# First layer of a graph network: rows of x gathered raw and normalised in the ring, with other gather bookkeeping

**Profiler page.** How to read it: one execution, slowest core, us unless ns; L and a number is a source line. 1 busy time by engine, 2 the same in 40 slices (tenths; PEclk the granted TensorE clock), 3 DMA queues, 4 the chain that set the end, 5 groups by cost and what they waited for, 6 DMA issues and landing times.

```text
span 4025.5 us, 58212 instructions
## 1 busy us (share of the span) xinstructions
PE 3056.8 (76%) x12631; PEld 2308.1 (57%) x12631; DVE 868.5 (22%) x1278; ACT 428.3 (11%) x1119; POOL 2917.3 (72%) x3092
## 2 busy tenths in 40 slices
PE   1776767777677777767768998899886778777777
PEld 1555555555455555555556676667664666665665
DVE  5221112112111121112112222222221222222221
ACT  3000000000000000000011111111111111111111
POOL 3777777777677777777767777777746777777775
PEclk6888888888788788888888999999987888988888
DMA  7433433433444343433334444444433443343442
GB/s 197 115 114 114 115 114 113 115 114 114 112 115 115 114 114 114 115 114 114 112 105 127 129 129 128 126 129 129 127 89 96 115 115 113 114 114 115 114 115 84
DMA packets 226544, 470.72 MB, mean 117 GB/s; under 512 B 65667, under 2 KB 127254, under 8 KB 226202
## 3 DMA queue, kind: packets, MB, share of 16 engines
q0 software_dynamic: 147648, 403.37, 35.1%
q10 hardware_dynamic: 50298, 41.55, 3.5%
q1 hardware_dynamic: 28256, 22.01, 2.1%
HBM read 428.29 MB, written 38.40 MB: 116 GB/s over the span
## 4 chain that ended last, share of the span: by engine, by line
POOL 70%; issue 23%; PE 4%; DMA 1%; ACT 1%; DVE 1%; ACTq 0%; POOLq 0%; SPq 0%; DVEq 0%
POOL ring L597 70%; PE ps L1035 2%; DMA ring<-h_dram,idx 1%; ACT Hs L655 0%; PE pB L343 0%; PE pD L367 0%; DMA onehot<-in_edge_type_dram 0%; PE pC L358 0%; PE pD L368 0%; DVE tT L765 0%; DMA h_dram<-Hs 0%; PE pA L336 0%; PE pB L344 0%; PE pB L376 0%; ACTq L623 0%
## 5 line engine op out<-in xcount | busy, mean ns | idle before, releaser
L1035 PE MATMUL ps<-ring,onehot 128*125 x7200 | 2091.8, 438 | 900.7 <-DMA ring<-h_dram,idx 621.2
L597 POOL DMA_INDIRECT ring<-h_dram,idx x2307 | 2185.9, 947 | 795.4 <-issue 758.8
L1035 PEld LDWEIGHTS ps<-ring,onehot 128*125 128x125 f32 x7200 | 1464.6, 216 | 1356.9 <-issue 1133.3
L597 POOL DMA_INDIRECT ring<-msg_dram,idx x769 | 728.8, 948 | 282.5 <-issue 234.1
L861 DVE SCALAR_TENSOR_TENSOR onehot<-dstf,bound,pI 128x2250 f32<-128x2250 f32 x200 | 511.5, 2558 | 41.8 <-issue 41.8
L399 ACT COPY tT<-pA 128x500 f32<-128x500 f32 (+1 forms) x200 | 104.7, 523 | 2489.8 <-PE pA L336 2488.9
L452 DVE TENSOR_SCALAR aggn<-ps,rdeg 125x256 f32<-125x256 f32 x150 | 72.5, 484 | 846.7 <-PE ps L1035 844.9
L458 DVE SCALAR_TENSOR_TENSOR Hs<-pB,Hs 125x256 f32<-125x256 f32 x100 | 42.4, 424 | 694.7 <-PE pB L344 694.7
L343 PE MATMUL pB<-wl,tT 128*125 128x256 f32 x600 | 183.0, 434 | 3.4 <-ACT tT L399 3.4
L343 PE MATMUL pB<-wr,tT 128*125 128x256 f32 x600 | 177.5, 424 | 0.0
L343 PEld LDWEIGHTS pB<-wl,tT 128*125 128x125 f32 x600 | 131.1, 219 | 30.0 <-issue 4.0
(11 more groups left out here) (131 smaller groups left out, 1230.1 us busy)
## 6 DMA issues: line engine op xcount, KB each, us to landing
ring<-h_dram SPq DMA_DIRECT2D x4992, 1.0 KB
ring<-h_dram,idx POOLq DMA_INDIRECT x2307, 2.8
ring<-msg_dram SPq DMA_DIRECT2D x1664, 1.0 KB
ring<-msg_dram,idx POOLq DMA_INDIRECT x769, 2.7
h_dram<-Hs ACTq DMA_DIRECT2D x100, 112.0 KB
msg_dram<-scr ACTq DMA_DIRECT2D x50, 224.0 KB
xt<-in_x_dram ACTq DMA_DIRECT2D x50, 125.0 KB
Hs<-in_x_dram SPq DMA_DIRECT2D x10, 560.0 KB
```

The lines of the kernel that those rows point to most:

```text
L597: g.indirect_dma_start(ring[:, (c % R) * W:(c % R) * W + D], None, table, bass.IndirectOffsetOnAxis(idx[:, c:c + 1], 0))\
L1035: i = pe.matmul(ps[q][0:TN, 0:n], onehot[:, q, j, :], ring[:, bass.ds(offs[j], n)], start=(j == 0), stop=(j == J - 1))
```

**Old kernel.**

| | before |
|---|---|
| median of 3 runs | 4030.16 us |
| profiled execution, its own time | 4027.65 us |
| span of its profile | 4025.5 us |
| busy: PE / DVE / ACT / POOL | 3056.8 / 868.5 / 428.3 / 2917.3 us |
| first gather starts, first layer's window of tiles | 62.8 us, to about 1044 us |
| chain that ended last: POOL, issue, PE | 70%, 23%, 4% |
| PE clock granted from 105 to 1040 us | 0.84 of full speed |

**Computes.**

```python
h = jnp.maximum(_layernorm(x, axis=-1), 0.0)
h = h.at[0].set(mask_embed)
for i in range(3):
    agg = segment_sum(h[src], dst, num_segments=N) / deg
    z = agg @ Wl[i] + b[i] + h @ Wr[i]
    z = (z - rmean[i]) * rsqrt(rvar[i] + EPS) * gamma[i] + beta[i]
    if i != 2: z = relu(z)
    h = z + h
x = x + h
msgs = relu(relu(hx @ W[rel].T + b[rel]) @ W[rel].T + b[rel])[src]   # hx: relu of layernorm(x)
x = x + mlp(gates(segment_sum(msgs, dst)))
```

**Modification.** The first layer (L = 0) gathers rows of x itself. Each unit of 4 gathered chunks (or one row chunk) is normalised in its ring slots: statistics and scales on VectorE, root and ReLU on ScalarE, and TensorE's first-layer products wait for `s_lnc` instead of the gather. A second extra column marks edges from node 0, which get the mask embedding by a correction of the sum. The tables of x in `Hs` are normalised in the first ten tiles. The first 64 gathers start as soon as the indices are there. A gather semaphore covers 2 chunks instead of 8. SyncE's offsets are in bytes, and it fetches every 44th chunk (17 instead of 13; in the first layer GpSimd takes the first of them).

```diff
-W = D + 1
+W = D + 2
...
-GRP = 8
+GRP = 2
...
-ROWS_EVERY = 58
+ROWS_EVERY = 44
...
+LU = 4
...
+UNITS = []
+for c0 in range(0, CHUNKS, LU):
+    UNITS.append((c0, [c for c in range(c0, min(c0 + LU, CHUNKS)) if c not in ROW_CHUNKS]))
+    UNITS += [(c, [c]) for c in range(c0, min(c0 + LU, CHUNKS)) if c in ROW_CHUNKS]
+
+
+def units_to(c):
+    return max(u + 1 for u, (_, cs) in enumerate(UNITS) if min(cs) <= c)
+
+
+def units_of(t):
+    first, last = (units_to(min(s_high(i) + J - 1, CHUNKS - 1)) if i >= 0 else 0 for i in (t - 1, t))
+    return range(first, last)
...
@@ SyncE @@
-                sp.wait_ge(s_h0, 32 * STEPS)
...
-                    table, nodes = (H[L], N) if L < LAYERS else (MSG, 2 * N)
-                    flat = table.rearrange("(a n) d -> a (n d)", a=1)
+                    table, nodes = ((x, H[1], H[2])[L], N) if L < LAYERS else (MSG, 2 * N)
+                    flat = table.rearrange("(a n) d -> a (n d)", a=1).bitcast(U8)
...
-                                sp.dma_start(ring[p0 + u:p0 + u + 1, at:at + D], flat[:, bass.ds(rows[u], D)])\
+                                sp.dma_start(ring[p0 + u:p0 + u + 1, at:at + D].bitcast(U8),
+                                             flat[:, bass.ds(rows[u], 4 * D)])\
                                     .then_inc(s_row[m % ROW_SEMS], 16)
...
@@ GpSimd @@
             g.wait_ge(s_idx0, 2)
-            g.wait_ge(s_h0, 32 * STEPS)
+            for c in range(R):
+                if c not in by_rows(0):
+                    gather(c, x, idx0)
...
@@ ScalarE @@
+            def unit_root(u):
+                a.wait_ge(s_uv, u + 1)
+                ready(a, s_lnc, u - 1)
+                a.activation(usc[:, u % 2, 0, :], umv[:, u % 2, :, 1], ACT.Sqrt, bias=eps_col[:, :]).then_inc(s_usq, 1)
+
+            def unit_rows(u):
+                c0, cs = UNITS[u]
+                a.wait_ge(s_ur, u + 1)
+                for c in cs:
+                    rows = ring[:, slot(c) * W:slot(c) * W + D]
+                    i = a.activation(rows, rows, ACT.Relu, bias=usc[:, u % 2, 1, c - c0:c - c0 + 1],
+                                     scale=usc[:, u % 2, 0, c - c0:c - c0 + 1])
+                i.then_inc(s_lnc, 1)
...
+                        if L == 0:
+                            if t + 1 < STEPS:
+                                norm_rows(t + 1)
+                            if t + 1 < TILES:
+                                units(units_of(t + 1))
+                            if t > 0:
+                                a.wait_ge(s_new, k)
+                                store_rows(a, H[1], Hs[:, (t - 1) * D:t * D], t - 1, s_st[(t - 1) % 2])
...
                         ready(a, s_z, k - 1)
                         act_turned(a, L, k, q)
...
@@ VectorE @@
+                def unit_stats(u):
+                    nonlocal un
+                    c0, cs = UNITS[u]
+                    for c in cs:
+                        if c in ROW_CHUNKS and c not in by_rows(0):
+                            v.wait_ge(s_first, 16)
+                        elif c in ROW_CHUNKS:
+                            m = ROW_CHUNKS.index(c)
+                            v.wait_ge(s_row[m % ROW_SEMS], row_count(0, m))
+                        else:
+                            v.wait_ge(s_rows[rows_sem(c)], rows_count(0, c))
+                        v.bn_stats(ust[:, u % 2, c - c0, :], ring[:, slot(c) * W:slot(c) * W + D]).then_inc(s_un, 1)
+                        un += 1
+                    v.wait_ge(s_un, un)
+                    for c in cs:
+                        i = v.bn_aggr(umv[:, u % 2, c - c0, :], ust[:, u % 2, c - c0, :])
+                    i.then_inc(s_uv, 1)
+
+                def unit_scales(u):
+                    nonlocal un
+                    c0, cs = UNITS[u]
+                    n = len(cs) if cs[0] in ROW_CHUNKS else min(LU, CHUNKS - c0)
+                    root, shift = usc[:, u % 2, 0, 0:n], usc[:, u % 2, 1, 0:n]
+                    marks = slots[:, slot(cs[0]) if n == 1 else c0 % R:, D + 1][:, 0:n]
+                    v.tensor_scalar(marks, idx0[:, c0:c0 + n], 0, None, ALU.is_equal).then_inc(s_un, 1)
+                    un += 1
+                    v.wait_ge(s_usq, u + 1)
+                    ready(v, s_lnc, u - 1)
+                    v.reciprocal(root, root).then_inc(s_un, 1)
+                    v.wait_ge(s_un, un + 1)
+                    v.scalar_tensor_tensor(root, idx0[:, c0:c0 + n], 0.0, root, ALU.is_gt, ALU.mult).then_inc(s_un, 1)
+                    v.wait_ge(s_un, un + 2)
+                    v.scalar_tensor_tensor(shift, umv[:, u % 2, 0:n, 0], -1.0, root, ALU.mult, ALU.mult)\
+                        .then_inc(s_ur, 1)
+                    un += 2
+
+                def units(us):
+                    for u in us:
+                        if u == us[0]:
+                            unit_stats(u)
+                        if u + 1 in us:
+                            unit_stats(u + 1)
+                        unit_scales(u)
...
-                        dve_aggn(v, L, t, q, ps[q][0:TN, 0:D], ps[q][0:TN, D:W])
+                        if L == 0:
+                            dve_degree(v, t, ps[q][0:TN, D:D + 1])
+                            v.tensor_copy(stat[0:TN, q, 0:1], ps[q][0:TN, D + 1:W]).then_inc(s_cnt0, 1)
+                            v.wait_ge(s_cnt0, t * 2 + 1)
+                            v.scalar_tensor_tensor(ps[q][0:TN, 0:D], maskb, stat[0:TN, q, 0:1], ps[q][0:TN, 0:D],
+                                                   ALU.mult, ALU.add).then_inc(s_cnt0, 1)
+                            v.wait_ge(s_cnt0, t * 2 + 2)
+                        dve_aggn(v, L, t, q, ps[q][0:TN, 0:D])
                         if k + 2 < (LAYERS + 1) * TILES:
                             hot(k + 2)
+                        if L == 0 and t + 1 < STEPS:
+                            norm_rows(t + 1)
+                        if L == 0 and t + 1 < TILES:
+                            units(units_of(t + 1))
                         if L < LAYERS - 1:
                             dve_new(v, k, t)
...
@@ TensorE @@
-                            pe.wait_ge(s_rows[rows_sem(c)], rows_count(L, c))
                             landed = len([r for r in ROW_CHUNKS if r <= c])
-                            if landed > waited:
+                            if L == 0:
+                                pe.wait_ge(s_lnc, units_to(c))
+                            else:
+                                pe.wait_ge(s_rows[rows_sem(c)], rows_count(L, c))
+                            if L > 0 and landed > waited:
...
```

More of the change, by code:

```diff
@@ L8 @@
 I32 = mybir.dt.int32
+U8 = mybir.dt.uint8
 ALU = mybir.AluOpType
@@ L83, in row_slot, with slot, by_rows @@
     return R + m % (RPAD - R)
+def slot(c):
+    return row_slot(ROW_CHUNKS.index(c)) if c in ROW_CHUNKS else c % R
+def by_rows(L):
+    return ROW_CHUNKS[1:] if L == 0 else ROW_CHUNKS
 def row_count(L, m):
-    mine = [i for i in range(NRC) if i % ROW_SEMS == m % ROW_SEMS]
-    return 16 * P * (L * len(mine) + mine.index(m) + 1)
+    whole = [(i, r) for i in range(L + 1) for r in range(NRC) if r % ROW_SEMS == m % ROW_SEMS]
+    return sum(16 * P for i, r in whole if ROW_CHUNKS[r] in by_rows(i) and (i, r) <= (L, m))
+UNITS = []
[7 more added lines that the diff above has]
+    return range(first, last)
 def last_reader(c):
@@ L147, in gnn @@
         idx_st = sb("idx_st", [P, FG], I32)
+        ust = sb("ust", [P, 2, LU, 6])
+        umv = sb("umv", [P, 2, LU, 2])
+        usc = sb("usc", [P, 2, 2, LU])
         sidx = sb("sidx", [NRC, 2, P], I32)
-        ln_flat = tT[0:TN, :, :, :].rearrange("p q k n -> p (q k n)")
-        lns = ln_flat[:, 0:6 * TILES].rearrange("p (t k) -> p t k", k=6)
-        lnm = ln_flat[:, 6 * TILES:9 * TILES].rearrange("p (t k) -> p t k", k=3)
+        lns = sb("lns", [TN, XB, 6])
+        lnm = sb("lnm", [TN, XB, 3])
         scr = sb("scr", [P, 3840])
@@ L168, in gnn @@
         ot = cut(1750, 2 * D).rearrange("p (q d) -> p q d", q=2)
-        bn = cut(0, 2 * LAYERS * D).rearrange("p (k d) -> p k d", k=2)
-        bnrow = scr[0:1, 1536:1536 + 3 * LAYERS * D].rearrange("p (k d) -> p k d", k=3)
+        bn = wih[:, :, :].rearrange("p k n -> p (k n)")[:, 0:2 * LAYERS * D].rearrange("p (k d) -> p k d", k=2)
+        bnrow = scr[0:1, 0:2 * LAYERS * D].rearrange("p (k d) -> p k d", k=2)
+        maskb = xt[0:TN, 1, :]
         hot_flat = onehot[:, :, :, :].rearrange("p q j n -> p (q j n)")
@@ L182, in gnn @@
         ef_dst, ef_src = edge_block(3), edge_block(4)
-        ef_msg = cut(0, CP).rearrange("p (j e) -> p j e", e=P)
-        junk = cut(CP, BLOCKS * (P - 1)).rearrange("p (j e) -> p j e", e=P - 1)
+        e_late = (STEPS - 2) * XB * D
+        junk = Hs[:, e_late:e_late + BLOCKS * (P - 1)].rearrange("p (j e) -> p j e", e=P - 1)
+        ef_msg = Hs[:, e_late + XB * D:e_late + XB * D + CP].rearrange("p (j e) -> p j e", e=P)
         before = cut(2 * CP, TILES * BLOCKS).rearrange("p (t j) -> p t j", j=BLOCKS)
@@ L190, in gnn @@
```

(181 more changed lines are left out.)

**Predicted.** It took a serial loop of VectorE, ScalarE and TensorE to bound the first layer. Loop +390, first tiles' normalising +25, earlier start -30 and fewer gathers -15 sum to +370 us: 4400 us, range 4260 to 4560.

**After the run.** The edit cost 8.8% of the run time.

| | before | after |
|---|---|---|
| median of the runs | 4030.53 us (4 runs) | 4385.89 us (4 runs) |
| ratio, 95% interval | | 1.0881 (1.0862 to 1.0900) |
| span of the profile | 4025.5 us | 4378.9 us |
| busy: PE / DVE / ACT / POOL | 3056.8 / 868.5 / 428.3 / 2917.3 us | 3167.4 / 1341.6 / 879.3 / 2909.6 us |
| first gather; first sum of the first layer | 62.8; 100.6 us | 12.8; 68.0 us |

The kernel became 8.8% slower. The table divides it up: 33 us less up to the first sum, 411 us more over the 49 tiles (1348.5 against 937.7), 2 us more from the last sum to the next pass (10.6 against 8.3), and 27 us less from there to the end (2951.8 against 2978.9). That makes +353 us, the difference of the two spans.

A forecast was written before the change was run, and what follows sets the result against it.

The forecast's parts named there:

- a serial loop: First layer, from one tile's sum to the next: about 27.5 us a tile, 8 above the gathers' pace, +390 us.
- the first tiles' extra work: First layer: the first nine tiles also normalise 5 tiles of x, 3 us each, +25 us.
- The copy and the store's issue: First layer, in each tile's loop: ScalarE's turn of the tile and the issue of the store, 1.5 us.
- The weights: First layer, in each tile's loop: TensorE's 10 matmul records for the weights, 2.5 to 3 us.
- The gathers' pace: GpSimd before the change: about 1.25 us a chunk, 15.6 chunks or 19.6 us a tile, other engines waiting.
- The earlier start: Start of the kernel: without waiting for the normalised table, gathers start some 35 us earlier, worth about 30 us.
- Four gathers fewer in each later pass: GpSimd in three layers: four gathers fewer in each save 15 us, if SyncE keeps up.
- Whether SyncE keeps up with every 44th chunk: SyncE's chunk fetches: a chunk in 55 us instead of 72 needs cheaper issues; a slower SyncE would raise the time.
- The strongest way to the other side: First layer: units overlap the products so far that gathers still set the pace, 3985 us; given little chance.
- VectorE's head: First layer, in each tile's loop: VectorE from the sum to the one-hot's end, 4.5 us with the mask's correction.

The follow-up runs named there:

- the bookkeeping alone: The kernel before with only two gathers to a semaphore, SyncE's byte addresses and every 44th chunk, its first layer unchanged: 3980.98 us, ratio 0.9892.

**Why the prediction was right.**

The forecast was slower, 4400 us with a range of 4260 to 4560; measured were 4385.89 us. The main cause is a serial loop in the first layer, at 27.5 us a tile where the gathers need 19: sum of tile t, VectorE's corrections and one-hot, the units of tile t+1 (groups of four gathered chunks that VectorE and ScalarE normalise in the ring), ScalarE's copy of the turned tile t, the weights, the last ten products. Over 49 tiles it adds 411 us, the first tiles' extra work included. Starting the units a tile earlier left the time at 4376.5 us, because the copy still stood behind them; moving the turn and its copy ahead of them left 4111.6 us; both together gave 3944.3 us, below the kernel before (4022.3 us on that chip), with all the normalising still done. It is the order of the work and not its amount.

Point by point:

- The loop was forecast at 27.5 us a tile, from terms that add up to 26.8 to 27.3. It took 27.45 in one tile, and 26.8 in the mean of the last 40, which have no other work. Two terms were off and nearly cancelled. The copy and the store's issue were put at 1.5 us and took about 0.5, since the store's issue (734.67 to 735.46 us) went on while ScalarE's last rows ran (up to 736.73). The weights were put at 2.5 to 3 us and took 4.4, since TensorE ran at half its clock there (below).
- Over 49 tiles the loop and the first tiles' extra work were forecast at 390 + 25 = 415 us; 411 us were measured. Here too two misses offset each other: 26.8 us is 7.7 above the gathers' 19.14, where 8 were forecast, and the first nine tiles, which also normalise rows of x, took 3.7 us more each, 34 us together. The gathers' pace was forecast at 19.6 us, since it counted SyncE's chunks among GpSimd's; the 769 gathers alone give 19.2.
- The earlier start was forecast at 30 us, from gathers that start 35 us earlier. The first sum came 32.6 us earlier, but the gathers 50 us (12.8 instead of 62.8 us): the first sum also waits for VectorE, which folds the batch norm's scales into the weights (43.4 to 56.1 us) ahead of the first tile's last units. That this term came out is partly luck.
- Four gathers fewer in each later pass were forecast at 15 us in three passes; 27 us were measured. This term was mis-sized. The gathers gave only about 7 us in this trace, as one took 1.2535 us from start to start here and 1.2500 before; in the kernel with the bookkeeping alone one took 1.2502, and the gathers gave 14 us, near the forecast. Why they were slower in the one trace is open. The ends of passes, which the forecast left out, gave the other 20: from the last gather of the second layer to the next pass GpSimd's wait fell from 16.1 to 14.2 us, of the third from 48.4 to 37.7 us, and from the last gather to the end it was 22.7 instead of 30.5 us. That two gathers to a semaphore, instead of eight, let TensorE follow closer is the likely reason; no run separated it from the other bookkeeping, which together gained 41 us in four passes.
- Whether SyncE keeps up with every 44th chunk was left open. It does: in a stretch of the second layer 348 of its DMAs took 140.1 us without a wait for a slot, 0.40 us each. Before, 243 took 134.9 us, of which 19.5 were one such wait, so 0.47 each. 128 of them are now 52 us, and the 43 gathers of a period 54 us. No run separates SyncE's byte offsets from the rest of the bookkeeping.
- The strongest way to the other side, that the units overlap the products until the gathers set the pace, is what the two changes of order together brought about: 3944 us. The forecast's 3985 us for it was too high: it counted the later passes with 15 us and the earlier start with 30, where the last sum of the first layer came 49 us earlier than before (988.9 against 1038.3 us). It was given little weight because VectorE's head, the units and the last products alone were put at 24 us a tile; the forecast's own terms for these (4.5 + 13.2 + 4.6) make 22.3. With the copy alone moved ahead a tile took 22.4 us, and only with the units a tile further ahead as well 18.8. As written, the order forbids it.

**What to carry to other kernels.**

When work moves from ahead of a pipeline into it, draw the loop through all engines from one tile's sum to the next and add it up; the busy shares (in the first layer 50% for VectorE and 36% for ScalarE) do not show it. Engines that take their work in order close such loops: put the step that another engine waits for (here a copy of 0.5 us) ahead of the batch of work for the next tile, and run that batch a tile further ahead. One of the two may bring nothing by itself: with the batch alone further ahead (4376.5 us) the wait only moved to the next link, from the rows to the copy. The copy alone ahead brought most of the gain (4111.6 us), and both together took the loop away (3944.3 us).

**What the runs showed of the hardware.**

The loop that made TensorE wait also made it slower. Windows of one tile after the change (us from the span's start, length, busy of PE, PEld, DVE, ACT, POOL, granted clock of TensorE, DMA share, GB/s), and of the kernel with only the turn moved:

```profile
723.30:729.50 6.20, 0.00 (x0) 0.00 (x0) 5.94 (x32) 2.67 (x6) 4.67 (x6) 0.55 0.37 105
729.50:732.70 3.20, 3.16 (x8) 2.49 (x8) 2.97 (x19) 3.11 (x8) 2.45 (x3) 0.50 0.45 125
732.70:737.30 4.60, 0.63 (x2) 0.00 (x0) 0.62 (x5) 4.25 (x9) 3.53 (x4) 0.50 0.46 128
737.30:741.10 3.80, 3.77 (x9) 2.56 (x9) 0.00 (x0) 0.00 (x0) 0.26 (x1) 0.51 0.20 63
741.70:746.20 4.50, 4.50 (x22) 3.88 (x22) 0.42 (x1) 0.00 (x0) 0.00 (x0) 1.00 0.01 2
```

```profile
726.00:728.30 2.30, 2.30 (x11) 1.47 (x9) 0.00 (x0) 1.29 (x3) 1.69 (x3) 1.00 0.34 101
```

TensorE stood still from 721.2 to 729.5 us while its granted clock fell, ran four products at the lower of its two levels (1.2 GHz), waited again, and ran the weights there too: 8 records in 3.75 us, against 1.73 us for the same 8 at 2.4 GHz in the other kernel, where products came just before. So some 2 us of this tile's loop are the clock's, an estimate from these two tiles. Over the first layer's tiles the mean granted clock was 0.84 before, 0.72 after the change and again 0.84 with both changes of order. The Trainium skill, "TensorE: Matmul & The Clock Gate", section "HAM oscillation — how this bites in real kernels", tells of a kernel that restarts every tile at the lower clock after waiting for a DMA; the trace agrees (0.50 granted for the four products behind the wait), with a wait for ScalarE in its place.
